# A two-layer graph convolution on one core: adjacency tiles as the stationary operand, key fetches paced by tile pairs, node values split earlier

### Which function is being tuned?

```
norm = dis[s] * dis[d]                       # s, d: edges and own loops
conv(x, W, b) = segment_sum((x @ W)[s] * norm, d) + b
g = conv(relu(conv(service_emb, W1, b1)), W2, b2)
x = concat(user_emb[user_idx], g[context_idx].reshape(512, 96))
out = x @ fc_W + fc_b                        # 512 x 6250, fp32
```

### What does the change do?

- **Stationary adjacency.** In both layers each adjacency tile is the 128 x 128 fp8 weight, and the 96 bf16 feature columns of its source chunk move (`spread`): for a full group 196 matmuls of 96 columns in place of 49 of 512. The sums now have destinations on partitions: 128 x (4 x 96).
- **Weights applied first.** X0 is multiplied with W1 during the sort: four rounds of transposes and fp32 matmuls with a block-diagonal 128 x 128 W1b, copied by ScalarE. GpSimd clears W1b and W2b first, and SyncE's loads of the blocks wait for it.
- **Between the layers.** After `set_y`, VectorE's `post_sum` adds the three parts (a reduction over k) and does scale, bias, relu, scale. At pair 13 of the next group TensorE turns the result (`turn_x`), ScalarE copies it at pair 14 (`copy_x`), and at pair 17 TensorE multiplies with W2b (`linear_x`). VectorE's `post_split` of that group comes a round later, ahead of the second half of one-hots. In the second layer VectorE reads the sums straight from PSUM (reduction, scale, bias), and TensorE and ScalarE have no step there.
- **Keys.** The second mask instruction writes 16-bit values into a ring of eight (`mk16`), and `pick` is bf16. The fetches wait for `masked` in place of `picked`, and for the pairs of two groups before at offsets `PACE`.
- **Output.** Six PSUM banks in place of four, four buffers of up to 1,130 columns in place of 512, and 24 stores in place of 52, alternately from SyncE's and ScalarE's queues.

The diff, cut; the branch for lists with too many equal keys, and the field positions that move with the 16-bit values, are left out.

```diff
+MRING = 8
+PACE = (-14, -8, -2, 4)
 LAG = 3
+TURN_X, COPY_X, LINEAR_X = 13, 14, 17
...
+            out_v = out.rearrange("(p b) n -> p b n", b=BB)
+            for n in range(mine, BB * len(OUT_W), 2):
+                b, j = divmod(n, len(OUT_W))
+                eng.wait_ge(fc_read, b * len(NCH) + sum(1 for c, w in NCH if c < OUT_AT[j] + OUT_W[j]))
+                eng.dma_start(out_v[:, b, OUT_AT[j]:OUT_AT[j] + OUT_W[j]], res[:, n % 4, 0:OUT_W[j]]).then_inc(stored[n % 4], 16)
...
-            for k in range(3):
-                sp.dma_start(W1s[k * D:(k + 1) * D, :], W1).then_inc(weights_in, 16)
-                sp.dma_start(W2s[k * D:(k + 1) * D, :], W2).then_inc(weights_in, 16)
+            sp.wait_ge(blocks_zero, 1)
+            for k in range(GC):
+                sp.dma_start(W1b[k * D:(k + 1) * D, k * D:(k + 1) * D], W1).then_inc(weights_in, 16)
+                sp.dma_start(W2b[k * D:(k + 1) * D, k * D:(k + 1) * D], W2).then_inc(weights_in, 16)
...
+            nc.gpsimd.memset(W1b[:], 0.0)
+            nc.gpsimd.memset(W2b[:], 0.0).then_inc(blocks_zero, 1)
...
                 for dd in range(chunks_of(g)):
                     d, n = first_chunk(g) + dd, fetched_before(g) + dd
                     if n >= RD:
-                        pool.wait_ge(picked, n - RD + 1)
+                        pool.wait_ge(masked, n - RD + 1)
+                    if g >= 2 and pairs_before(g - 2) + PACE[dd] > 0:
+                        pool.wait_ge(filled, pairs_before(g - 2) + PACE[dd])
                     for q in range(NQ2):
...
+            for r in range(4):
+                w = min(4, NG - 4 * r)
+                c = min(4 * GC, NH - 4 * GC * r) * D
+                act.wait_ge(w1_turned, r + 1)
+                nc.scalar.copy(X_T[:, 0:w * P], pp[2][:, 0:w * P]).then_inc(w1_copied, 1)
+                act.wait_ge(w1_done, r + 1)
+                nc.scalar.copy(X0[:, 4 * GC * r:4 * GC * r + c // D, :].rearrange("p h f -> p (h f)"), pp[2][:, BANK:BANK + c]).then_inc(w1_set, 1)
...
-                w = chunks_of(g) * P
-                nc.scalar.copy(y_s[:, g % 2, 0:w], psY[0:D3, 0:w]).then_inc(y_set, 1)
+                    act.wait_ge(x_set, g - 1)
+                w = chunks_of(g) * D3
+                nc.scalar.copy(y_s[:, g % 2, 0:w], psY[:, 0:w]).then_inc(y_set, 1)
+
+            def copy_x(g):
+                act.wait_ge(x_turned, g + 1)
+                if g:
+                    act.wait_ge(z_done, g)
+                w = chunks_of(g) * D
+                nc.scalar.copy(x_T[0:w, :], psT[0:w, :]).then_inc(x_copied, 1)
...
                     if g and k == LAG - 1:
                         set_y(g - 1)
+                    if g and k == COPY_X:
+                        copy_x(g - 1)
             set_y(NG - 1)
+            copy_x(NG - 1)
...
                 for i, g in enumerate(ORDER):
-                    act.wait_ge(y2_done, i + 1)
-                    if i >= 2:
-                        act.wait_ge(z2_done, i - 1)
-                    w = chunks_of(g) * P
-                    nc.scalar.copy(y_s[:, i % 2, 0:w], pp[i % 3][0:D3, 0:w]).then_inc(y2_set, 1)
-                    if i >= 2:
-                        write_table(i - 2, ORDER[i - 2])
-                for i in range(NG - 2, NG):
-                    write_table(i, ORDER[i])
+                    write_table(i, g)
...
+            write_out(act, 1)
...
             def on_turn(step, cur, stages, turns):
                 histogram(units_by(stages, turns + 1))
                 if turns == LAST_TURN:
-                    dve.wait_ge(nodes_in, 32)
+                    V.tensor_copy(same_bf[:], same_block[:, 0:NH])
+                    dve.wait_ge(w1_set, 4)
                     dve.wait_ge(dis_ready, 1)
                     V.tensor_tensor(X0, X0, dis_w(0, NH), ALU.mult).then_inc(rest_ready, 1)
...
                 V.tensor_scalar(tile, tile, low_key[:, d:d + 1], high_key[:, d:d + 1], ALU.max, ALU.min).then_inc(clipped, 1)
                 dve.wait_ge(clipped, n + 1)
-                V.tensor_scalar(tile, tile, low_key[:, d:d + 1], key_step[:, d:d + 1], ALU.subtract, ALU.mult).then_inc(masked, 1)
+                if n >= MRING:
+                    dve.wait_ge(picked, n - MRING + 1)
+                V.tensor_scalar(mk16[:, n % MRING, :, :].rearrange("p q t -> p (q t)"), tile, low_key[:, d:d + 1], key_step[:, d:d + 1],
+                                ALU.subtract, ALU.mult).then_inc(masked, 1)
...
+                V.tensor_copy(code.bitcast(F32)[:, 0:nt], psX[:, 0:nt]).then_inc(fields, 1)
...
+            def thirds_of(y, w):
+
+                return y[:, 0:w * D3].rearrange("p (h k f) -> p h f k", k=3, f=D)
+
+            def nodes_one(x, g, joined):
 
                 c, w = first_chunk(g), chunks_of(g)
-                V.tensor_tensor(x, z, dis_w(c, w), ALU.mult).then_inc(read[0], 1)
-                dve.wait_ge(read[0], read[1])
-                ins = V.tensor_tensor(x, x, bias[:, layer:layer + 1, :].to_broadcast((P, w, D)), ALU.add)
-                if layer == 1:
-                    return ins
-                joined(ins)
-                joined(V.scalar_tensor_tensor(out=x, in0=x, scalar=0.0, in1=dis_w(c, w), op0=ALU.max, op1=ALU.mult))
+                joined(V.tensor_tensor(x, x, dis_w(c, w), ALU.mult))
+                joined(V.tensor_tensor(x, x, bias[:, 0:1, :].to_broadcast((P, w, D)), ALU.add))
+                return V.scalar_tensor_tensor(out=x, in0=x, scalar=0.0, in1=dis_w(c, w), op0=ALU.max, op1=ALU.mult)
+
+            def post_sum(g):
+                w = chunks_of(g)
+                x = xs[:, g % 2, 0:w, :]
+                dve.wait_ge(y_set, g + 1)
+                link(V.tensor_reduce(x, thirds_of(y_s[:, g % 2, :], w), axis=AX.X, op=ALU.add))
+                nodes_one(x, g, link).then_inc(x_set, 1)
...
+            def split_z(g, joined, x):
+
+                c, w = first_chunk(g), chunks_of(g)
+                z = psZ[:, 0:w * D].rearrange("p (h f) -> p h f", f=D)
                 for part in range(2):
-                    joined(V.tensor_copy(parts[1][:, c:c + w, part, :], x))
-                    joined(V.tensor_tensor(x, x, parts[1][:, c:c + w, part, :], ALU.subtract))
+                    joined(V.tensor_copy(parts[1][:, c:c + w, part, :], x if part else z))
+                    joined(V.tensor_tensor(x, x if part else z, parts[1][:, c:c + w, part, :], ALU.subtract))
                 return V.tensor_copy(parts[1][:, c:c + w, 2, :], x)
 
-            def z_of(tile, g):
-                return tile[:, 0:chunks_of(g) * D].rearrange("p (h f) -> p h f", f=D)
-
-            def post(g):
+            def post_split(g):
                 dve.wait_ge(z_done, g + 1)
-                if g >= 2:
-                    dve.wait_ge(x_done, g - 1)
-                after_layer(z_of(psZ, g), xs[:, g % 2, 0:chunks_of(g), :], g, 0, link, (z_read, g + 1)).then_inc(x_done, 1)
+                split_z(g, link, xs[:, g % 2, 0:chunks_of(g), :]).then_inc(x_done, 1)
...
+                if g:
+                    post_split(g - 1)
...
-                post(g)
+                post_sum(g)
                 if g == 2:
                     set_bad()
+            post_split(NG - 1)
...
             with dve.If(is_bad == 0):
                 for i, g in enumerate(ORDER):
-                    dve.wait_ge(z2_done, i + 1)
-                    to_table((psX, psY)[i % 2], i, g, (z2_read, i + 1))
+                    x = xt[:, i % 4, 0:chunks_of(g), :]
+                    if i >= 4:
+                        dve.wait_ge(table_out[i % 4], 16 * (i // 4))
+                    dve.wait_ge(y2_done, i + 1)
+                    V.tensor_reduce(x, thirds_of(pp[i % 3], chunks_of(g)), axis=AX.X, op=ALU.add).then_inc(y2_read, 1)
+                    dve.wait_ge(y2_read, i + 1)
+                    to_table(i, g, x, link)
...
-                    if n >= 4:
-                        dve.wait_ge(stored[n % 4], 16 * (n // 4))
-                    V.tensor_tensor(res[:, n % 4, 0:w], ps[n % 4][:, 0:w], fcb[:, c:c + w], ALU.add).then_inc(res_ready, 1)
+                    j = max(k for k in range(len(OUT_W)) if OUT_AT[k] <= c)
+                    u = b * len(OUT_W) + j
+                    if c == OUT_AT[j] and u >= 4:
+                        dve.wait_ge(stored[u % 4], 16 * (u // 4))
+                    V.tensor_tensor(res[:, u % 4, c - OUT_AT[j]:c - OUT_AT[j] + w], bank(n)[:, 0:w], fcb[:, c:c + w], ALU.add).then_inc(fc_read, 1)
...
+            pe.wait_ge(nodes_in, 32)
+            pe.wait_ge(weights_in, 16 * (2 * GC + 2))
+            for r in range(4):
+                mine = range(4 * r, min(4 * r + 4, NG))
+                if r:
+                    pe.wait_ge(w1_copied, r)
+                for j in mine:
+                    w = min(GC, NH - j * GC) * D
+                    ins = nc.tensor.transpose(pp[2][0:w, (j - 4 * r) * P:(j - 4 * r + 1) * P],
+                                              X0[:, j * GC:j * GC + w // D, :].rearrange("p h f -> p (h f)"), ident[:])
```

(54 more changed lines are left out.)

153 lines of the change are left out of this document (76 added, 77 removed).

### Where does the old version spend its time?

One profiled execution on the slowest core, in us unless ns is written; L12 is line 12 of the kernel. 1 busy time (PEld: TensorE's weight loads), 2 busy tenths in 40 slices (PEclk: granted clock), 3 DMA queues, 4 the chain that ended last, 5 costly groups with the idle time before them and its releaser, 6 DMA issues.

```text
span 1048.2 us, 18364 instructions
## 1 busy us (share of the span) xinstructions
PE 778.9 (74%) x7657; PEld 568.2 (54%) x7657; DVE 783.0 (75%) x1196; ACT 565.4 (54%) x1211; POOL 172.6 (16%) x122
## 2 busy tenths in 40 slices
PE   0170658785949389721489899999999999999688
PEld 0150546563736267511467777777777656666433
DVE  9999497997695997897899999999999410000066
ACT  0390559775848288600378888898889900000000
POOL 0000000002000000004744545455520000000220
PEclk9965666555555555555699999999999999999899
DMA  4000000000000000002131434333330087756167
GB/s 94 1 2 0 1 1 2 1 2 4 1 1 1 1 2 2 1 0 56 34 144 53 175 113 159 129 144 144 144 135 1 6 363 290 300 193 251 15 212 282
DMA packets 32148, 90.67 MB, mean 87 GB/s; under 512 B 19357, under 2 KB 21277, under 8 KB 29502
## 3 DMA queue, kind: packets, MB, share of 16 engines
q1 hardware_dynamic: 21790, 81.16, 20.2%
q0 software_dynamic: 3648, 6.69, 3.0%
q10 hardware_dynamic: 6624, 1.60, 0.7%
HBM read 45.28 MB, written 44.16 MB: 85 GB/s over the span
## 4 chain that ended last, share of the span: by engine, by line
DVE 57%; PE 31%; issue 7%; ACT 3%; DMA 2%; POOL 0%; DVEq 0%; ACTq 0%
DVE arena L874 14%; PE pp L1178 12%; DVE arena L730 11%; DVE arena L729 8%; PE pp L1056 4%; DVE arena L863 4%; PE psY L1040 4%; PE pp L1231 3%; DVE arena L700 2%; PE psY L1041 2%; DVE arena L832 2%; PE pp L1100 2%; DVE arena L703 2%; DVE arena L718 1%; ACT arena L566 1%
## 5 line engine op out<-in xcount | busy, mean ns | idle before, releaser
L566 ACT ACTIVATE arena<-pp 128x1024 fp8e4<-128x1024 f32 x307 | 283.1, 1052 | 89.6 <-PE pp L1100 89.1
L525 ACT ACTIVATE arena<-iota_lo,arena 128x128 fp8e4<-128x128 f32 x785 | 231.5, 393 | 77.8 <-PE psY L1040 46.8
L1100 PE MATMUL pp<-arena 128*128 128x128 fp8e4 x2401 | 190.2, 224 | 39.9 <-DVE arena L874 39.0
L1100 PEld LDWEIGHTS pp<-arena 128*128 128x128 fp8e4 x2401 | 165.4, 102 | 94.8 <-issue 44.5
L486 POOL DMA_INDIRECT arena<-ordered_keys,window x98 | 155.0, 1581 | 364.5 <-DVE parts L820 228.4
L1041 PE MATMUL psY<-arena 128*128 128x49 fp8e4 x1563 | 214.3, 213 | 0.0
L1037 PE MATMUL psY<-arena 128*128 128x49 fp8e4 x778 | 161.7, 214 | 69.2 <-DVE arena L718 69.2
L1113 PE MATMUL psY<-arena,parts 128*96 128x512 fp8e4 (+1 forms) x637 | 182.0, 375 | 0.5 <-ACT y_s L554 0.5
L1040 PE MATMUL psY<-arena 128*128 128x49 fp8e4 x785 | 167.0, 218 | 17.3 <-ACT arena L525 15.2
L874 DVE TENSOR_TENSOR arena<-arena 128x3072 int32<-128x3072 bf16 (+3 forms) x52 | 165.6, 3229 | 0.1
L1041 PEld LDWEIGHTS psY<-arena 128*128 128x128 fp8e4 x1563 | 148.3, 115 | 0.5
(11 more groups left out here) (179 smaller groups left out, 690.8 us busy)
## 6 DMA issues: line engine op xcount, KB each, us to landing
adjacency_spill<-arena SPq DMA_DIRECT2D x9, 3136.0 KB, 10.8
arena<-adjacency_spill SPq DMA_DIRECT2D x9, 3136.0 KB, 11.2
out_dram<-arena SPq DMA_DIRECT2D x48, 256.0 KB, 2.3
arena<-in_L_rec_fc_W_dram SPq DMA_DIRECT2D x1, 3125.0 KB, 11.3
arena<-in_L_rec_fc_b_dram SPq DMA_DIRECT2D x1, 3125.0 KB, 10.9
arena<-ordered_keys,window POOLq DMA_INDIRECT x98, 3.0
adjacency_spill<-arena SPq DMA_DIRECT2D x1, 784.0 KB, 4.6
arena<-adjacency_spill SPq DMA_DIRECT2D x1, 784.0 KB, 4.4
```

Of the source, the lines that this page charges most:

```text
L525: nc.scalar.activation(step_lo[:, s % LORING, :], iota_half[:], ACT.Sign, bias=neg_lo[:, c:c + 1], saturate=False).then_inc(lo_ready, 1)
L566: nc.scalar.activation(adj8[g % SLOTS][:, n0 * P:n1 * P], pp[gp % 3][:, 0:(n1 - n0) * P], ACT.Copy, saturate=False).then_inc(evicted, 1)
L1100: ins = MM(pp[gp % 3][:, (n - n0) * P:(n - n0 + 1) * P], oh8[h][0][:, n - a, :], oh8[h][1][:, n - a, :], start=True, stop=True)
```

### What were the times without the change?

| | before |
|---|---|
| median of 3 runs | 1049.21 us (1047.53 to 1050.67) |
| the profiled execution | 1050.32 us, of which the span is 1048.2 us |
| busy: TensorE, its weight loads | 778.9 us (74%), 568.2 us (54%) |
| busy: VectorE, ScalarE, GpSimd | 783.0 us (75%), 565.4 us (54%), 172.6 us (16%) |
| mean granted clock of TensorE | 0.783 |
| chain that ended last | VectorE 57%, TensorE 31%, issue 7% |

### What did the forecast say?

VectorE was taken to bound the adjacency stage at 26.6 us a group and TensorE the second layer. Terms 2.1 + 3.0 - 1.6 - 38.4 - 0.5 - 5.0 = -40.4 us gave 1009 us, range 1001 to 1030.

### Did it help?

Run time went down by 2.6%.

The changed kernel takes 1023.08 us (median of four, 1018.68 to 1024.22) against 1049.94 of before (four runs beside it): ratio 0.974, 95% interval 0.970 to 0.977. It is faster by 27 us, where 40 were forecast. Its profiled execution took 1022.52 us, with a span of 1020.6 against 1048.2.

What follows compares the result with a forecast made beforehand.

Steps and rivals of the forecast that it cites:

- The price of a tile: TensorE's 96-column matmul with a new 128 x 128 fp8 weight takes 42 ns, the weight load being hidden.
- The rivals of 96 and 55 ns: No overlap of load and matmul, 96 ns a tile, about 1190 us, chance 0.06; 55 ns, about 1041, chance 0.08.
- The second layer: TensorE's tiles and own rows at 42 ns, loads hidden: 104.3 us after 142.7, so -38.4 us.
- `turn_x` after layer 2's start: In the second layer, the last group's turn waits for VectorE's sum, then turning and multiplying: 1.4 us.
- VectorE: mis-sized: Adjacency stage: reduction +5.5 us, moved `post_split` -1.4, bf16 picks -2.0; sum +2.1 us (0 to 5).
- the spread fetches: Adjacency stage: spreading GpSimd's fetches changes VectorE's waits for keys by 0.
- TensorE's stop: Adjacency stage: TensorE waits at pair 13 for `post_sum`, slow clock after, and runs some three microseconds behind.
- The last group: End of the adjacency stage: TensorE's lag counts once, +3.0 us (1 to 5); layer 2 starts at once, -1.6 us.
- VectorE doesn't wait: Adjacency stage: fills end 29.5 to 31 us after the group's start, before VectorE needs them at 31.6.
- The rival of a closed loop: Adjacency stage: fills end after 31.6 us, VectorE waits, round 28.7 us, +15 us, about 1024; chance 0.12.
- the loads as the bound: Second layer: loads don't overlap, the last lands four microseconds late, fc_b ends late; about 1027 us, chance 0.08.
- The sort stage, the last copy, the output stage: Sort stage 0; from the layer to the output -0.5 us; output stage -5 us (0 to -6.5).

Runs made afterwards that it cites:

- the old gating: Changed kernel, turn at pair 13, with GpSimd's fetches waiting for `picked` again instead of masks and pairs: 1022.91 us, ratio 0.9742 to the kernel before.

### Why was the prediction right or wrong?

**The price of a tile: right.** 42 ns were taken from the histogram's 25 ns and the slope of the builds; it is 42.5, with load and matmul overlapped, over stretches of 196. The rivals of 96 and 55 ns are out. The Trainium skill (TensorE: Matmul & The Clock Gate, Back-to-back issue gap) gives about 81 ns for 128 columns; the trace disagrees, since the builds, with 128 columns, take 55 ns in the changed kernel too (eight from 813.54 to 813.98).

**The second layer: the step that failed.** It was "2,401 tiles and 49 own rows at 42 ns", with nothing for TensorE's own supply. The layer took 114.7 us where 104.3 were forecast. Half a nanosecond more a tile makes 1.2 us, and the waits for issue 8.5. `turn_x` and its multiplication took 0.5 us where 1.4 were counted. The last 1.6 us are mostly what is in flight when TensorE stops, and a few stretched blocks. I had looked at the loads as data ("hidden too, with little to spare"), and as data they were hidden: TensorE never waited for one. They cost in another way. The change turns 637 matmuls into 2,401 with a weight load each. The layer of before fetched 6 packets of instructions, the new one 20, while the DMA engines are full.

Shown: each wait ends just after a block of instructions has landed; the waits depend on the loads' bytes and shrink by more than in proportion when these do; and with paced loads they vanish for 40 us at the same traffic. That the loads come from the same engines as the blocks, and that a block queues behind them, is what fits all three; the time at which a block was asked for stands in no trace.

**`turn_x` after layer 2's start: 1.4 us taken, nothing lost.** It came at 849.90 without a wait.

**VectorE: mis-sized, +5.4 for +2.1.** From group 2's one-hots (541.07, now 538.54) to the last group's (807.83, now 813.24) ten rounds grew by 7.9 us, 0.8 each; I had 0.55. With short masks a round is 27.1 to 27.2 us, 0.4 to 0.5 over before, so the new operations were about right. The stretched masks add the other 0.3, where I had written "0" for the spread fetches because I looked only at what VectorE waits for, not at how long its operations take. The start was right: 2.5 us earlier at group 2. VectorE's two waits for picks fell from 3.3 to 0.7 us, and to 1.4 with the old gating, so that the bf16 picks are worth 1.9 of the 2.0 forecast and the early fetches 0.7. Two smaller parts cancel: the keys were there 0.7 us later, and the split of group 0 moved out (0.8).

**TensorE's stop: right in mechanism. The last group: right in size, with luck.** The stop is 3.2 to 5.2 us, in one piece ahead of `turn_x`, with the slow clock behind it, and the last group with the start at once costs +1.6 where 3.0 - 1.6 were forecast. But in the other four traces with this adjacency stage and gating the same stretch is 35.0, 36.3, 37.2 and 37.2 us long, so +1.7 to +3.8, by how long VectorE waits for fills in the last group. "VectorE doesn't wait" was one of the prediction's own signs of being wrong. In the rounds it held (0.3 us in all), in the last group it did not (1.05 us here, up to 3.4). The rival of a closed loop is not what happened: it needs that wait in every round, and no trace has more than 1.1 us of it in all its rounds together. The stop's price was larger than its lag, since without it the masks are short too.

**The total.** The forecast range of 1001 to 1030 us holds the measured 1023 because it was drawn to take in two rivals, the loop (1024) and the loads as the bound (1027). Neither happened, and that their times lie near the measured one is chance. The sum itself missed by 13 us.

**The sort stage, the last copy, the output stage: right.** The W1 rounds ended at 35.1 us, and ScalarE still waited 8.7 us before 48.48. The first masks start 0.7 us later than before (488.51 against 487.81), but the other traces lie between 487.8 and 488.8, that of the kernel before with the new output stage at 488.28, so this is no cost of the change. The last copy gave -0.7 and the output stage -5.9.

### What carries over to other kernels?

When a change trades few wide matmuls for many narrow ones, count the instructions per microsecond and look at what else the DMA engines do in that stretch; the loads can be hidden as data and still starve an engine of its program. Pace such loads by the consumer's progress rather than issuing each as soon as its place is free. A small dependent step belongs where its input is ready: moving the turn by seven pairs, or the sum by one block, gave five to six microseconds. And read a term in more than one trace: one wait in the last group was 1.05 us in one execution and 3.4 in another with the same adjacency stage.

### What did the runs show of the hardware that was not expected?

- TensorE stood up to 2.5 us (2.8 in one variant) at boundaries of 256 instructions while the DMA share was 0.8 to 1.0. All 86 such waits in twelve traces end 1.2 to 1.6 us after a packet of 16 KB from the instruction queue has landed. With one seventh of the adjacency loads TensorE stood only 0.5 us at the layer's start and 1.4 us once, under the loads of fc_W and fc_b. With the loads paced it had no wait from 884 to 924 us, at a DMA share of 0.94.
- The profile can put such a wait on an engine: 1.0 us at 870.81 stood against VectorE, whose result had been there for some twenty microseconds.
- VectorE's mask operations on 128 x 256 values took 0.41 us or 0.57 us by where GpSimd's fetches fell. With the turn at pair 20 they overlapped fetches too and took 0.41, so what exactly stretches them stays open.
